# Two edge stages of a graph network: the visits of VectorE and SyncE written as loops, with a fourth load buffer and eight gather slots

## What was changed

VectorE and SyncE run the visits of both stages as loops of eight visits a turn, with the first and the last few visits kept outside. The words of a turn are read at its top (ten on VectorE, eight on SyncE). Waits are now for values that a register gives, and each gets a NOP of its own behind it. In `edge_mlp` the load buffers go from 3 to 4 and the gather slots from 4 to 8 pairs, and the slots move to another buffer on the chip. One wait of `add`, for the sum of the visit before the last, is dropped. TensorE, ScalarE and GpSimd keep their unrolled visits. The second stage's loops are cut to the same parts below.

```diff
...
-KB, RING, LAG = 3, 4, 2
+KB, RING, LAG = 4, 8, 2
...
-    gathered, dst_f = l_(EW, RING * PAIR * D), l_(EW, PAIR * PAIRS)
+    gathered, dst_f = G["extra"][0:EW, 0:RING * PAIR * D], l_(EW, PAIR * PAIRS)
...
+    def visits_from(eng, v, n):
+
+        _, words = nc.values_load_multi_w_load_instructions(
+            visit[0:1, bass.ds(v, n)], engines=[eng.engine], min_val=0, max_val=(MT - 1) * 512 + PAIR * (PAIRS - 1),
+            skip_runtime_bounds_check_because="each word is made of a pair below PAIRS and a tile below the tile count")
+        return words
...
-            for v in range(VISITS):
-                if v % 8 == 0:
-                    words = visits_of(eng, v, 8)
-                c, b = column_of(words[v]), v % KB
-                if v >= KB:
-                    eng.wait_ge(s_prod, v - KB + 1)
+            def load(v, u, word):
+                c, b = column_of(word), u % KB
+                if not isinstance(v, int) or v >= KB:
+                    eng.wait_ge(s_prod, v - (KB - 1))
+                    eng.nop(nofuse=True)
                 eng.dma_start(kmat[b][0:MW, :].bitcast(I32),
                               a["dst_all"].rearrange("(o e) -> o e", o=1)[:, bass.ds(c * EW, PAIR * EW)]
                               .to_broadcast([MW, PAIR * EW])).then_inc(s_km[b], 16)
                 eng.dma_start(kmat[b][MW:128, :],
                               a["edge_attr_64"][:, bass.ds(c * EW, PAIR * EW)]).then_inc(s_km[b], 16)
 
+            words = visits_of(eng, 0, 8)
+            for v in range(8):
+                load(v, v, words[v])
+            with eng.Fori(1, VISITS // 8) as i:
+                words = visits_from(eng, i * 8, 8)
+                for u in range(8):
+                    load(i * 8 + u, u, words[u])
...
-            def by_node(v):
-                b = v % KB
-                eng.wait_ge(s_km[b], 32 * (v // KB + 1))
-                eng.tensor_scalar(kmat[b][0:MW, :], kmat[b][0:MW, :].bitcast(I32), node[:, 0:1], tile_v[0:MW, v:v + 1],
-                                  ALU.subtract, ALU.is_equal).then_inc(s_ht, 1)
-
-            def by_edge(v, word):
+            def by_node(v, u):
+                b = u % KB
+                eng.wait_ge(s_km[b], (v // KB + 1) * 32 if isinstance(v, int) else (v - u) * (32 // KB) + (u // KB + 1) * 32)
+                eng.nop(nofuse=True)
+                eng.tensor_scalar(kmat[b][0:MW, :], kmat[b][0:MW, :].bitcast(I32), node[:, 0:1],
+                                  tile_v[0:MW, bass.ds(v, 1)], ALU.subtract, ALU.is_equal).then_inc(s_ht, 1)
+
+            def by_edge(v, u, word):
                 c = column_of(word)
-                if v >= 2:
+                if not isinstance(v, int) or v >= 2:
                     eng.wait_ge(s_tot, v - 1)
+                    eng.nop(nofuse=True)
                 for k in range(PAIR):
-                    ins = eng.tensor_scalar(hot[v % 2][:, k * MW:(k + 1) * MW], iota, tile_v[:, v:v + 1],
+                    ins = eng.tensor_scalar(hot[u % 2][:, k * MW:(k + 1) * MW], iota, tile_v[:, bass.ds(v, 1)],
                                             dst_f[:, bass.ds(c + k, 1)], ALU.add, ALU.is_equal)
                 ins.then_inc(s_hot, 1)
 
-            def add(v, word):
+            def add(v, u, word):
                 eng.wait_ge(s_gd, nc.s_assert_within((word & 511) >> 1, 0, PAIRS - 1,
                                                      skip_runtime_bounds_check_because=WITHIN) + 1)
+                eng.nop(nofuse=True)
                 eng.wait_ge(s_prod, v + 1)
-                if v >= 2:
-                    eng.wait_ge(s_tot, v - 1)
                 eng.nop(nofuse=True)
-                eng.tensor_tensor(rows[v % 2], PROD[v % 2], gathered[:, bass.ds(slot_of(word, RING) * D, PAIR * D)],
+                eng.tensor_tensor(rows[u % 2], PROD[u % 2], gathered[:, bass.ds(slot_of(word, RING) * D, PAIR * D)],
                                   ALU.add).then_inc(s_add, 1)
 
-            def collect(v, word):
+            def collect(v, u, word):
                 eng.wait_ge(s_tot, v + 1)
-                if v:
+                eng.nop(nofuse=True)
+                if not first_of_all(v):
                     eng.wait_ge(s_r, v)
+                    eng.nop(nofuse=True)
                 r = R[:, bass.ds(tile_of(word) * MW, MW)]
-                eng.tensor_tensor(r, r, SUM[v % 2], ALU.add).then_inc(s_r, 1)
-
-            words = visits_of(eng, 0, 8)
-            by_node(0)
-            by_edge(0, words[0])
-            for v in range(VISITS):
-                if v % 8 == 6 and v + 2 < VISITS:
-                    words = {k: words[k] for k in words if k >= v - 1}
-                    words.update(visits_of(eng, v + 2, 8))
+                eng.tensor_tensor(r, r, SUM[u % 2], ALU.add).then_inc(s_r, 1)
+
+            words = visits_of(eng, 0, 2)
+            by_node(0, 0)
+            by_edge(0, 0, words[0])
+            by_node(1, 1)
+            add(0, 0, words[0])
+            by_edge(1, 1, words[1])
+            AHEAD = VISITS - 8
+            with eng.Fori(0, AHEAD // 8) as i:
+                words = visits_from(eng, i * 8, 10)
+                for u in range(1, 9):
+                    v = i * 8 + u
+                    by_node(i * 8 + (u + 1), u + 1)
+                    add(v, u, words[u])
+                    collect(i * 8 + (u - 1), u - 1, words[u - 1])
+                    by_edge(i * 8 + (u + 1), u + 1, words[u + 1])
+            words = visits_of(eng, AHEAD, 8)
+            for v in range(AHEAD + 1, VISITS):
                 if v + 1 < VISITS:
-                    by_node(v + 1)
-                add(v, words[v])
-                if v:
-                    collect(v - 1, words[v - 1])
+                    by_node(v + 1, v + 1)
+                add(v, v, words[v])
+                collect(v - 1, v - 1, words[v - 1])
                 if v + 1 < VISITS:
-                    by_edge(v + 1, words[v + 1])
-            collect(VISITS - 1, words[VISITS - 1])
+                    by_edge(v + 1, v + 1, words[v + 1])
+            collect(VISITS - 1, VISITS - 1, words[VISITS - 1])
...
+            words = visits_of(eng, 0, 8)
+            eng.wait_ge(s_blank, 2)
+            for v in range(8):
+                if v >= 4:
+                    eng.wait_ge(s_tr, v // 2 - 1)
+                attributes_in(v, v, words[v])
+            with eng.Fori(1, EDGE_VISITS // 8) as i:
+                words = visits_from(eng, i * 8, 8)
+                for u in range(8):
+                    if u % 2 == 0:
+                        eng.wait_ge(s_tr, i * 4 + u // 2 - 1)
+                        eng.nop(nofuse=True)
+                    attributes_in(i * 8 + u, u, words[u])
...
-            def hots(v, word):
+            def softplus(v, u):
+                b = u % DEPTH
+                eng.wait_ge(s_ln, v + 1)
+                eng.nop(nofuse=True)
+                eng.scalar_tensor_tensor(soft[b], PROD[b], 0.0, soft[b], ALU.max, ALU.add).then_inc(s_sp, 1)
+
+            def hots(v, u, word):
                 c = column_of(word)
-                if v >= DEPTH:
-                    eng.wait_ge(s_tot, v - DEPTH + 1)
+                if not isinstance(v, int) or v >= DEPTH:
+                    eng.wait_ge(s_tot, v - (DEPTH - 1))
+                    eng.nop(nofuse=True)
                 for k in range(PAIR):
...
-            def message(v, word):
-                b, c, at = v % DEPTH, column_of(word), slot_of(word, SLOTS)
+            def message(v, u, word):
+                b, c, at = u % DEPTH, column_of(word), slot_of(word, SLOTS)
                 eng.wait_ge(s_sp, v + 1)
+                eng.nop(nofuse=True)
                 eng.wait_ge(s_gd, nc.s_assert_within((word & 511) >> 1, 0, PAIRS - 1,
                                                      skip_runtime_bounds_check_because=WITHIN) + 1)
                 eng.nop(nofuse=True)
...
-            def collect(v, word):
+            def collect(v, u, word):
                 eng.wait_ge(s_tot, v + 1)
-                if v:
+                eng.nop(nofuse=True)
+                if not first_of_all(v):
                     eng.wait_ge(s_r, v)
+                    eng.nop(nofuse=True)
                 r = S[:, bass.ds(tile_of(word) * P, P)]
-                eng.tensor_tensor(r, r, SUM[v % 2], ALU.add).then_inc(s_r, 1)
...
+            words = visits_of(eng, 0, 8)
+            for v in range(8):
+                softplus(v, v)
+                hots(v, v, words[v])
+                message(v, v, words[v])
                 if v >= 2:
-                    collect(v - 2, words[v - 2])
+                    collect(v - 2, v - 2, words[v - 2])
+            with eng.Fori(1, EDGE_VISITS // 8) as i:
+                words = visits_from(eng, i * 8 - 2, 10)
+                for u in range(8):
+                    softplus(i * 8 + u, u)
+                    hots(i * 8 + u, u, words[u + 2])
+                    message(i * 8 + u, u, words[u + 2])
+                    collect(i * 8 + u - 2, u, words[u])
```

(46 more changed lines are left out.)

## The computation

```python
# second layer: messages from both ends of an edge and its 64 features
row, col = (edge_index[0], edge_index[1])
msg_in = jnp.concatenate([node_features[row], node_features[col], edge_features], axis=1)
h = jax.nn.relu(msg_in @ W1.T + b1)
messages = h @ W2.T + b2
agg = jax.ops.segment_sum(messages, col, num_segments=node_features.shape[0])
upd_in = jnp.concatenate([node_features, agg], axis=1)
g = jax.nn.relu(upd_in @ U1.T + c1)
return g @ U2.T + c2
...
# fourth layer: a filter from 20 features of the edge, times the gathered row
h = x @ W_in.T + b_in
Wij = shifted_softplus(f_ij @ W_f.T + b_f) * rcut_ij[:, None]
x_ij = h[idx_j] * Wij
agg = jax.ops.segment_sum(x_ij, idx_i, num_segments=n_atoms)
return shifted_softplus(agg @ W_out.T + b_out)
```

## The kernel as it stood

| | before |
|---|---|
| median of 3 runs | 2329.87 us (2328.96 to 2332.38) |
| the profiled execution: its time / its span | 2331.21 us / 2329.5 us |
| instructions | 42960 |
| busy over the span: PE / PEld / DVE / ACT / POOL | 81% / 58% / 66% / 39% / 59% |
| 575 to 1110 us, most of `edge_mlp`: PE / DVE / ACT / POOL busy | 469.17 / 372.50 / 104.00 / 381.31 us of 535 |
| 1690 to 2290 us, with `interaction`: PE / DVE / ACT / POOL busy | 423.62 / 442.41 / 353.11 / 408.50 us of 600 |

### Its profile

How to read it: one execution, slowest core, us unless ns; L and a number is a source line. 1 busy time by engine, 2 the same in 40 slices (tenths; PEclk the granted TensorE clock), 3 DMA queues, 4 the chain that set the end, 5 groups by cost and what they waited for, 6 DMA issues and landing times. The chain is left out here.

```text
span 2329.5 us, 42960 instructions
## 1 busy us (share of the span) xinstructions
PE 1887.9 (81%) x8321; PEld 1347.3 (58%) x8321; DVE 1535.5 (66%) x4666; ACT 913.0 (39%) x2111; POOL 1363.1 (59%) x1337
## 2 busy tenths in 40 slices
PE   3888668887798999988879989989986776767666
PEld 2666435555788888877655545545564554545454
DVE  6999681113677777777455676585567777777775
ACT  2999111112122222222136055074044666666663
POOL 1000137774477777777418858857826777777771
PEclk9999698888755555556579999999987777777777
DMA  0000101111344444444311111111132222222221
GB/s 11 0 0 0 44 4 17 18 18 11 109 119 118 118 118 120 118 119 116 99 34 17 17 16 18 17 16 18 19 132 70 65 65 65 64 65 65 64 64 39
DMA packets 195712, 128.60 MB, mean 55 GB/s; under 512 B 138368, under 2 KB 177985, under 8 KB 194614
## 3 DMA queue, kind: packets, MB, share of 16 engines
q0 software_dynamic: 40256, 60.21, 12.1%
q1 hardware_dynamic: 151415, 58.11, 10.3%
q10 hardware_dynamic: 3841, 8.16, 1.0%
HBM read 106.83 MB, written 13.34 MB: 52 GB/s over the span
## 5 line engine op out<-in xcount | busy, mean ns | idle before, releaser
L2134 POOL DMA_INDIRECT adj<-h_rows,adj x416 | 396.5, 953 | 154.1 <-issue 76.8
L1202 POOL DMA_INDIRECT work<-p_rows,small x416 | 395.8, 952 | 126.7 <-issue 107.2
L1561 POOL DMA_INDIRECT edge_rows<-pay,small x289 | 353.8, 1224 | 88.7 <-issue 86.9
L2351 PE MATMUL ps<-adj 128*128 128x125 f32 x928 | 208.7, 362 | 160.1 <-DVE adj L2229 154.6
L2351 PEld LDWEIGHTS ps<-adj 128*128 128x128 f32 x928 | 171.0, 254 | 257.0 <-issue 159.4
L1369 PE MATMUL ps<-work 128*128 x1024 | 292.7, 439 | 22.5 <-DVE work L1260 20.3
L1380 PE MATMUL ps<-small,work 128*128 128x64 f32 x1024 | 248.3, 396 | 41.5 <-issue 39.7
L1321 ACT ACTIVATE work<-work 128x256 f32<-128x256 f32 x256 | 106.6, 416 | 435.8 <-DVE work L1279 417.0
L1380 PEld LDWEIGHTS ps<-small,work 128*128 128x128 f32 x1024 | 235.5, 318 | 62.8 <-issue 61.1
L1369 PEld LDWEIGHTS ps<-work 128*128 128x128 f32 x1024 | 231.7, 314 | 32.1 <-issue 30.0
L1923 PE MATMUL ps<-adj,work 125*128 (+2 forms) x1008 | 206.1, 361 | 21.4 <-DVE work L1652 21.4
(11 more groups left out here) (388 smaller groups left out, 3064.4 us busy)
## 6 DMA issues: line engine op xcount, KB each, us to landing
work<-dst_all SPq DMA_DIRECT2D x256, 64.0 KB
work<-edge_attr SPq DMA_DIRECT2D x256, 64.0 KB
edge_rows<-pay,small POOLq DMA_INDIRECT x425, 2.7
work<-p_rows,small POOLq DMA_INDIRECT x416
adj<-h_rows,adj POOLq DMA_INDIRECT x416
adj<-adj SPq DMA_DIRECT2D x232, 24.0 KB
pay<-edge_pay SPq DMA_DIRECT2D x106, 46.9 KB
adj<-edge_rows ACTq DMA_DIRECT2D x1, 2496.0 KB
```

The source lines that it names most:

```text
L1202: eng.indirect_dma_start(gathered[:, at:at + D], None, p_rows[:, :], bass.IndirectOffsetOnAxis(ap=src_i[:, c:c + 1], axis=0)).then_inc(s_g ...
L1561: eng.indirect_dma_start(edge_rows[:, :], bass.IndirectOffsetOnAxis(ap=place[:, k:k + 1], axis=0), pay[:, k * ROW:(k + 1) * ROW], None).th ...
L2134: eng.indirect_dma_start(gathered[:, at:at + D], None, h_rows[:, :], bass.IndirectOffsetOnAxis(ap=row3_i[:, c, DST_C:DST_C + 1], axis=0)). ...
L2351: ins = eng.matmul(SUM[v % 2], msg[b][:, k * D:(k + 1) * D], hot[b][:, k * P:(k + 1) * P], start=k == 0, stop=k == PAIR - 1)
```

## Timing with the edit

New time over old: 1.0045, so close to no change.

The changed kernel takes 2338.56 us (median of 9 runs, 2336.65 to 2347.26) beside 2328.86 us for the kernel before (10 runs, 2325.45 to 2333.75). The ratio is 1.0045, with a 95% interval of 1.0032 to 1.0058: slower by about 10 us. The profiled execution of the changed kernel took 2345.15 us, 6.6 us above that median, with a span of 2343.4 us, 13.9 us over the span before.

The account below looks back on a forecast made before the run. The prediction took GpSimd's gathers to bound both stages: nothing comes off its chain and VectorE's extra stays within its slack, so the sum is near zero, giving 2331 us, between 2322 and 2380.

Parts of the forecast that it names:

- two terms of its sum: VectorE's added work, estimated at 0.08 us a visit, and its slack, 0.21 us a visit in `edge_mlp`, 0.23 in `interaction`.
- GpSimd bounds both stages, and the change can take little from it: In both stages, 416 gathers at about 1.25 us each, some 520 us a stage; slots and fourth load buffer remove few waits.
- An earlier loop of VectorE runs with no visible idle time, so the turns need not show: An earlier VectorE loop shows no idle time before its instructions, so the new loops' turns need show none; no separate size.
- VectorE's extra is 0.08 us a visit: On VectorE, two more words and a branch cost about 0.6 us a turn, or 0.08 us a visit, within its slack.
- VectorE's slack is 0.23 us a visit: In `interaction`, VectorE's 52.6 us of waits for gathered rows, over 232 visits, were taken as its slack.
- More slots let GpSimd run ahead over a hiccup: With more gather slots, GpSimd can run ahead while a VectorE turn is held up; no size given.
- The prediction's way to the slower side: Registers and NOPs cost VectorE 0.3 us a visit more, passing slack by 0.16 us on 488 visits: 78 us, about 2408 us.

## Looking back

### Why the prediction's bound was right and its sum was not

The prediction named 2331 us and no change as the likeliest case, in a range of 2322 to 2380 us. The kernel became slower by 0.45% (0.32% to 0.58%), 2338.56 us beside 2328.86 us: inside the range and 0.3% above the time named. The cause is that VectorE's looped turn of eight visits in the fourth layer takes 18.4 us while the gathers of eight visits take 18.0 us. VectorE falls 0.4 us behind in each turn, the eight gather slots hide that until the last gather, and then the kernel waits for VectorE for 16.8 us where it waited for 6.2 us. That the time still came within 8 us of the prediction is in part luck, as two terms of its sum were too small and their effects nearly cancelled. With VectorE's visits of that layer alone unrolled again the ratio to the kernel before is 0.9991, and with the loop kept and its table of words moved by three words, which shortens a turn by 1.2 us, it is 0.9997.

- **GpSimd bounds both stages, and the change can take little from it: right, until VectorE's turn in the fourth layer grew past the gathers.** Its 416 gathers a stage stayed at 0.955 us each beside 0.952 to 0.953 us. The second layer's loops, fourth load buffer and added slots together bought nothing that shows: with everything changed but VectorE's visits of the fourth layer, the kernel is as fast as before within 0.24%. They were not tried apart. One reading was off: the prediction put most of GpSimd's gaps down to its own issue, but in the fourth layer that is 76.8 of 154.1 us. Of the rest, 27.6 us is one wait ahead of the first gather, and the others are 0.30 us each, as long as the gaps of its own issue, so the bound does not change.
- **An earlier loop of VectorE runs with no visible idle time, so the turns need not show: nearly right for the jump, wrong as a reason.** The branch takes 56 ns, and all that a turn's top holds besides the read of its words is 0.39 us of 2.70 us. But the earlier loop that served as evidence was not like this one: its body reads no words into registers and has no NOPs behind its waits. The Trainium skill, page "Runtime: NRT & Kernel Launch", section "Instruction fetch mechanics", states that a taken branch to a target outside the fetched window stalls the engine until it is fetched; no run here shows such a stall, as the 0.39 us leave little room for one, and none shows whether this loop's target lies outside that window.
- **VectorE's extra is 0.08 us a visit: the step that failed.** It counted two more words and a branch, about 0.6 us a turn. The words were priced well (2.31 us for ten, 1.87 us for eight), but the NOPs and register sums, which the prediction named, were not priced at all. An undisturbed visit went from 1.66 us to 1.80 us with the NOPs alone and to 1.89 us with the registers too, and two visits of each turn take 2.1 us. Before, eight visits without waits and the 1.67 us of idle time for the read of their words would take about 8 x 1.66 + 1.67 = 14.95 us, an estimate; in the loop a turn takes 18.42 us: 3.5 us more, or 0.43 us a visit. About 2.4 us of that lie in the visits and 1.0 us at the top of the turn. It takes both: with the visits unrolled and the NOPs alone kept, the kernel took 2332.46 us and its last sum came 6.4 us behind the last gather, and with the loop whole but a read of words 1.2 us shorter it took 2329.31 us and the sum came 6.7 us behind.
- **VectorE's slack is 0.23 us a visit: also too small, which kept most of the loss away.** It counted only the waits put down to GpSimd's stream. By the undisturbed visits it was (18.0 - 14.95) / 8 = 0.38 us, an estimate too. The two errors pulled the time in opposite directions: the extra passed the slack by (18.42 - 18.0) / 8 = 0.05 us a visit, for which the 14.95 us are not needed. The prediction's way to the slower side put the extra at 0.38 us, near the 0.43 us found, but with the smaller slack and for both layers that gave 78 us; the time rose by 10 us.
- **More slots let GpSimd run ahead over a hiccup: not tested for the slots that were added, which are the second layer's.** The fourth layer had eight before and after, and there they hid the loss: eight pairs are about 8 x 523.8 / 208 = 20 us of gathers, an estimate, and VectorE was 16.8 us behind at the end. The gaps of GpSimd put down to VectorE were 8.1 us in all in the changed kernel (24 gaps) and 27.7 us before (91 gaps of 0.30 us). Slots carry a hiccup, but a deficit that comes back in every turn is only put off to the end. When VectorE read its words twice, the slots were full early and the gathers of the fourth layer stretched from 523.8 to 605.8 us.
- **The second layer was equal by a hair.** There ten words take 1.07 us, VectorE's waits for gathered rows fell from 54.2 to 3.6 us, and the stage from first gather to last sum grew by 1.5 us only.

What stays open: the kernel with the second layer put back had a median higher still (ratio 1.0081), with an interval that touches that of the changed kernel, and the trace of its shortest execution does not say why; and with the NOPs alone the timed runs were 0.2% up while the profile, of one of the shorter executions, shows the stage as long as before.

### What to carry to other kernels

Before an engine's unrolled stream is made a loop, write down one undisturbed period of that engine beside the period of the engine that bounds the stage: the difference, and not the waits that the profile names, is what registers, NOPs and word reads may spend. Buffers hide a deficit until the stage ends, so look at the distance from the last input to the last output, and not only at the waits in between. A read of words into registers is worth its own line in the sum, and so is the place of the table that it reads.

### What the runs showed of the hardware

The time to read a table's words into VectorE's registers hangs on where the read begins. In the second layer, with the table at word 672 of its buffer, eight words took 0.60 us and ten 1.07 us. In the fourth, with the table at word 24031, eight took 1.87 us and ten 2.31 us, about 0.23 us a word. With that table at word 24034, VectorE's reads begin at 24032 plus a multiple of eight, and ten words took 1.08 us; SyncE's reads of eight, which begin at 24034 plus a multiple of eight, stayed at 1.67 us. All the quick reads began at a multiple of eight words in their buffer and none of the slow ones did; that this is the rule, three places do not prove. At either kind of place the two words past eight cost about the same, 0.47 and 0.45 us, so it is the first eight that got quicker. The Trainium skill, page "Runtime: NRT & Kernel Launch", section "Instruction fetch mechanics", gives about 200 ns for each register loaded, in bulk too, where it speaks of loads from HBM; the slow reads here, at 0.23 us a word, come near that, and the quick ones, at 0.07 to 0.11 us, do not.

A NOP of its own behind each wait is not free for an engine that is nearly full: five of them a visit cost 0.11 to 0.14 us (a median of 1.67 against 1.78 us, and 1.66 against 1.80 us in the visits shown). A likely reason is that VectorE's stream can no longer prepare the next operation's registers while the one before waits; the lengthening is measured, the reason is read from the order of the stream and was not tried apart.
